# Attention with a gated mixture of experts: early fetches of y into three row buffers, probabilities scaled before PV, residual added by TensorE

### What is the reference?

```python
xn = _layernorm(x, axis=-1)
# _L0_attn_ref(xn): residual = xn; the input is normalised once more, with gamma and beta
scores = jnp.einsum('bsk,btk->bst', q, k) * scale      # causal mask, then softmax
out = (attn @ v) @ o_proj
s = out + residual
# _L0_ffn_ref(xn): the 6 best experts of each token, and a shared expert
y = jnp.einsum('tei,ehi->teh', h, experts_w2)
routed_out = jnp.einsum('teh,te->th', y, combine)
g = _silu(routed_out + shared_out)
x = x + s * g
```

### What was edited?

Four things are changed together.

- POOL begins the fetches of y while the last pairs run: 4 once pairs 0 to 29 are stored, 4 more once pair 30 is, then the first 4 of batch 1, and the rest when pair 31 is stored. For that `finish`, which computes each token's rows and weights, runs twice per step in the first half of the pairs instead of once per step in all of them. The indices are read straight from `y_row`, without the copy to `yi_sb`, and the weights from `weight`.
- There are three row buffers instead of two; a buffer is fetched into again when its batch has been combined.
- ACT multiplies the probabilities by the inverse row sums before PE transposes them, PE adds the residual with a multiplication by the identity into the same bank, and ACT copies the result out. DVE's `attended` goes.
- The loop over batches is unrolled; the last batch is combined, closed and stored in two halves.

```diff
-        yg = [room(0, 2 * K * H)... for _ in range(2)]
+        ring = [gathered(1), gathered(0)]
...
+        ring.append(gathered(0))
...
@@ pool
-            pool.wait_ge(fin_done, 1)
-            pool.wait_ge(rounds_done, 1)
...
-                    pool.tensor_copy(yi_sb[i][:], y_row[:, bass.ds(2 * (2 * j + i), 2), :]).then_inc(yi_ready[i], 1)
...
+            pool.wait_ge(fin_step, 6 * NT)
+            for c in range(2):
+                pool.wait_ge(y_stored[c], 16 * (E // 4 - 1))
+            pool.sem_inc(gathers_begun, 1)
+            gather_ks(0, range(0, 2), yg_first, E // 2 - 2)
+
+            pool.wait_ge(y_stored[0], 16 * (E // 4))
+            pool.sem_inc(gathers_begun, 1)
+            gather_ks(0, range(2, 4), yg_first, E // 2 - 1)
...
+            gather_ks(1, range(0, 2), yg_first, E // 2 - 2)
+
+            pool.wait_ge(y_stored[1], 16 * (E // 4))
+            pool.sem_inc(gathers_begun, 1)
+            gather_ks(0, range(4, K), yg_rest)
+            gather_ks(1, range(2, K), yg_rest)
+            for b in range(2, NB):
+                if b >= RING:
+                    pool.wait_ge(combined, b - RING + 1)
...
@@ act
+            def scale_probs(b):
+                act.wait_ge(inv_ready, b + 1)
+                act.activation(probs[:, 0:P], probs[:, 0:P], ACT.Copy, scale=row_inv[:, 0:1])
+                act.activation(probs[:, P:3 * P], probs[:, P:3 * P], ACT.Copy, scale=row_inv[:, 1:2]).then_inc(scaled_ready, 1)
+
+            def att_evac(b):
+                act.wait_ge(pv_done, b + 1)
+                if b:
+                    act.wait_ge(final_step, 2 * b - 1)
+                act.copy(att, bank[6][:]).then_inc(pv_read, 1)
...
@@ vector
-            def attended(b):
-
-                dve.wait_ge(pv_done, b + 1)
-                for s in range(2):
-                    ins = dve.scalar_tensor_tensor(out=att[:, s * H:(s + 1) * H], in0=bank[6][:, s * H:(s + 1) * H],
-                                                   scalar=row_inv[:, s:s + 1],
-                                                   in1=xn_all[:, bass.ds(2 * b + s, 1), :].rearrange("p o d -> p (o d)"),
-                                                   op0=ALU.mult, op1=ALU.add)
-                ins.then_inc(pv_read, 1)
...
+                if b:
+                    combine(b - 1, range(0, 4))
                 hidden_here(1)
...
+            combine_last(0, range(K))
+            final(NB - 1, NB - 1, slice(0, H), 1)
+            combine_last(1, range(K))
+            final(NB - 1, NB, slice(H, 2 * H), 1)
...
@@ tensor
-                pe.wait_ge(probs_ready, b + 1)
+                pe.wait_ge(scaled_ready, b + 1)
...
+                for s in range(2):
+                    half = bank[6][:, s * H:(s + 1) * H]
+                    pe.matmul(half, ident[:], xn_all[:, 2 * b + s, :], start=True, stop=False)
+                    for v in range(s + 1):
+                        ins = pe.matmul(half, probs_t[:, (s + v) * P:(s + v + 1) * P], vo[:, v, :], start=False, stop=v == s)
+                ins.then_inc(pv_done, 1)
```

More of the change, by code:

```diff
@@ L52, in gated_moe_attention @@
     SW = [min(P, SI - m * P) for m in range(SC)]
-    LATE = 4
+    RING = 3
+    FIRST = [8, 4] + [K] * (NB - 2)
+    LAST = 2
+    REST = [2 * K - n for n in FIRST[:-1]] + [K - LAST]
     GROUPS, GT = 4, NT // 4
-    AHEAD = 6
     RA = 16
@@ L212, in gated_moe_attention @@
         row_inv = sb("row_inv", [2])
-        yi_sb = [sb(f"yi_sb{i}", [2, 8], U32) for i in range(2)]
-        wk_sb = sb("wk_sb", [2, 8])
+        yi_sb = sb("yi_sb", [8], U32)
+        wk_sb = sb("wk_sb", [8])
         x_in = [sem(f"x_in{g}") for g in range(GROUPS)]
@@ L244, in gated_moe_attention @@
         stats2_step, var2_ready, rstd2_step, shift2_ready = (sem(n) for n in ("stats2_step", "var2_ready", "rstd2_step", "shift2_ready"))
-        yi_ready, yg_in, yg_late, combined = sems("yi_ready"), sems("yg_in"), sems("yg_late"), sems("combined")
+        yg_first, yg_rest = ([sem(f"{n}{i}") for i in range(RING)] for n in ("yg_first", "yg_rest"))
+        yg_last = [sem("yg_last")] * RING
+        combined = sem("combined")
         z_ready, zt_done, zt_ready = sem("z_ready"), sem("zt_done"), sem("zt_ready")
@@ L277, in rounds @@
                         again(r)
+                if eng is nc.gpsimd:
+                    eng.wait_ge(rounds_done, 1)
+                    eng.sem_inc(gathers_begun, 1)
         def repeat(eng, r, count, body):
@@ L286, in repeat, with so_far @@
                 body(j)
[L288 to L297, removed]
+        def so_far(rows, b):
+            return sum(rows[b % RING:b + 1:RING])
         def in_extra(b):
-            return isinstance(b, int) and b in (0, NB - 1)
+            return b in (0, NB - 1)
         @block.sync
@@ L370, in _ @@
             first_weights(0)
-            for i in range(2):
-                sp.sem_inc(out_stored[i], 16)
             rounds(sp, experts, again)
             sp.sem_inc(rounds_done, 1)
[L376 to L380, removed]
+            for b in range(NB):
+                for s in range(2):
+                    sp.wait_ge(out_ready, 2 * b + s + 1)
+                    sp.dma_start(out_tiles[:, 2 * b + s, :], out_sb[b % 2][:, s * H:(s + 1) * H]).then_inc(out_stored[b % 2], 16)
             for i in range(2):
-                sp.wait_ge(out_stored[i], 16 * (NB // 2 + 1))
+                sp.wait_ge(out_stored[i], 16 * NB)
             sp.wait_ge(xn_stored, 16 * GROUPS)
@@ L464, in experts @@
                     for e in range(E):
+                        if e == E - 8:
+                            rstd2_of()
                         gather_x(e // 2 % 2, e % 2, e // 4, lambda h: slot_token[:, h, e:e + 1])
@@ L523, in _, with rstd2_of @@
-            repeat(pool, 0, NB // 2, two_batches)
+            def rstd2_of():
+                pool.wait_ge(var2_ready, 1)
+                pool.tensor_scalar(var_eps[:], mean_var2[:, :, 1], EPS, None, ALU.add).then_inc(rstd2_step, 1)
+                pool.tensor_scalar(minus_mean[:], mean_var2[:, :, 0], -1.0, None, ALU.mult).then_inc(rstd2_step, 1)
+                pool.wait_ge(rstd2_step, 2)
+                pool.tensor_tensor(rstd2[:], var_eps[:], minus_half[:], ALU.pow).then_inc(rstd2_step, 1)
+                pool.wait_ge(rstd2_step, 3)
+                pool.tensor_tensor(shift2[:], minus_mean[:], rstd2[:], ALU.mult).then_inc(shift2_ready, 1)
@@ new lines, in gather_y, with gather_ks @@
+            def gather_y(b, s, k, landed, pairs=E // 2):
+                pool.indirect_dma_start(ring[b % RING][:, s, k, :], None, y_rows[0:pairs * 2 * SLOTS, :],
+                                        bass.IndirectOffsetOnAxis(ap=y_row[:, 2 * b + s, k:k + 1], axis=0)).then_inc(landed[b % RING], 16)
+            def gather_ks(b, ks, landed, pairs=E // 2):
+                for k in ks:
+                    for s in range(2):
+                        gather_y(b, s, k, landed, pairs)
+            rounds(pool, experts, again)
@@ new lines, in _ @@
+            pool.wait_ge(fin_step, 6 * NT)
[6 more added lines that the diff above has]
+            gather_ks(0, range(2, 4), yg_first, E // 2 - 1)
+            for i in range(2):
+                for c in range(2):
+                    pool.wait_ge(xg_t_done[c][i], E // 4)
+                pool.wait_ge(hid_ready[i], E // 2)
@@ L526, in exps @@
+            for k in range(K):
+                gather_y(NB - 1, 0, k, yg_first)
+            for k in range(K):
+                gather_y(NB - 1, 1, k, yg_rest if k < K - LAST else yg_last)
         def exps(act, g):
@@ L645, in vo_evac, with ffn_tanh, last_tanh, batch @@
                 act.copy(vo.rearrange("p s d -> p (s d)"), bank[2][:]).then_inc(vo_ready, 1)
-            def ffn_tanh(b, i, n):
-                act.wait_ge(combined[i], n + 1)
+            def ffn_tanh(b):
+                act.wait_ge(combined, b + 1)
                 act.activation(ffn_th, ffn.rearrange("p s d -> p (s d)"), ACT.Tanh, scale=0.5).then_inc(ffn_th_ready, 1)
-            def batch(b, i, n):
-                first, last = (isinstance(b, int) and b == v for v in (0, NB - 1))
+            def scale_probs(b):
[7 more added lines that the diff above has]
+                act.copy(att, bank[6][:]).then_inc(pv_read, 1)
+            def last_tanh(s):
+                act.wait_ge(combined, NB + s)
+                act.activation(ffn_th[:, s * H:(s + 1) * H], ffn[:, s, :], ACT.Tanh, scale=0.5).then_inc(ffn_th_ready, 1)
+            def batch(b):
+                first, last = (b == v for v in (0, NB - 1))
                 act.wait_ge(bias_ready, b + 1)
@@ L667, in batch @@
                         gate_tanh(b + 1, c, m, bank[4 + c])
+                    if m == 0:
+                        scale_probs(b)
                 act.wait_ge(pt_done, b + 1)
                 act.copy(probs_t, bank[0][:, 0:3 * P]).then_inc(pt_ready, 1)
-                if not (isinstance(b, int) and b >= NB - 2):
+                if b:
+                    att_evac(b - 1)
```

(133 more changed lines are left out.)

82 lines of the change are left out of this document (26 added, 56 removed).

### What did one profiled run look like?

The page is one execution under the profiler, slowest core; times in us unless marked ns, Lnnn a source line. Parts: engine busy times, 40 slices in busy tenths (PEclk is TensorE's granted clock), DMA queues, the critical chain, the costliest instruction groups (busy, mean ns, idle before and its releaser), DMA issues.

```text
span 446.2 us, 7884 instructions
## 1 busy us (share of the span) xinstructions
PE 375.8 (84%) x2129; PEld 288.7 (65%) x2129; DVE 281.1 (63%) x932; ACT 152.6 (34%) x308; POOL 252.4 (57%) x289
## 2 busy tenths in 40 slices
PE   0995677999999999999999999967999999895120
PEld 0885565777776776776776777645888888684010
DVE  4689971466566665586565566641578968767625
ACT  2668542332332332331331332313534542341100
POOL 4432417755555555555556556027778777777771
PEclk9996998999999999999999999988999999999555
DMA  8561003588888888888878887323333333343331
GB/s 272 208 184 41 1 1 107 168 275 255 267 268 254 271 261 259 267 268 253 273 259 261 261 274 229 132 109 107 96 98 95 93 118 108 91 122 114 94 118 59
DMA packets 44535, 77.98 MB, mean 175 GB/s; under 512 B 6656, under 2 KB 32992, under 8 KB 44512
## 3 DMA queue, kind: packets, MB, share of 16 engines
q1 hardware_dynamic: 33056, 47.23, 32.4%
q0 software_dynamic: 10752, 29.37, 22.2%
q10 hardware_dynamic: 704, 1.12, 0.7%
HBM read 56.72 MB, written 20.97 MB: 174 GB/s over the span
## 4 chain that ended last, share of the span: by engine, by line
PE 61%; issue 13%; POOL 12%; DVE 9%; DMA 4%; ACT 1%; POOLq 0%; DVEq 0%; ACTq 0%
PE bank L1203 14%; PE bank L1218 12%; POOL space_a L519 10%; PE bank L1223 8%; PE bank L1192 7%; PE bank L1206 7%; PE bank L1138 3%; DMA space_a<-y_rows,yi_sb 2%; PE bank L1148 2%; DVE space_b L989 2%; PE bank L1117 2%; PE bank L1299 2%; DVE space_b L767 1%; DVE space_a L769 1%; PE bank L1308 1%
## 5 line engine op out<-in xcount | busy, mean ns | idle before, releaser
L449 POOL DMA_INDIRECT space_a<-xn_rows,slot_token x128 | 121.5, 949 | 99.9 <-PE bank L1192 53.1
L519 POOL DMA_INDIRECT space_a<-y_rows,yi_sb x96 | 104.2, 1086 | 33.9 <-issue 26.8
L598 ACT ACTIVATE space_a<-bank 128x512 f32<-128x512 f32 x64 | 34.7, 595 | 148.3 <-PE bank L1206 148.3
L822 DVE COPY space_a<-bank 128x512 f32<-128x512 f32 x64 | 41.2, 686 | 52.2 <-PE bank L1223 52.2
L1203 PE MATMUL bank<-space_a,w_sb 128*128 128x256 f32 x256 | 64.9, 397 | 0.0
L1218 PE MATMUL bank<-w_sb,space_a 128*128 128x256 f32 x256 | 60.7, 380 | 0.9 <-DVE space_a L822 0.9
L815 DVE SCALAR_TENSOR_TENSOR space_a<-space_a,bank 128x512 f32<-128x512 f32 x64 | 41.0, 681 | 31.6 <-ACT space_a L598 31.5
L1203 PEld LDWEIGHTS bank<-space_a,w_sb 128*128 128x128 f32 x256 | 47.1, 194 | 15.3 <-issue 9.9
L1218 PEld LDWEIGHTS bank<-w_sb,space_a 128*128 128x128 f32 x256 | 46.1, 190 | 6.6 <-issue 1.6
L989 DVE SCALAR_TENSOR_TENSOR space_b<-space_a,wk_sb,space_b 128x256 f32<-128x256 f32 x92 | 38.5, 477 | 15.7 <-DMA space_a<-y_rows,yi_sb 15.7
L1138 PE MATMUL bank<-xn_t,up_sb 128*128 128x256 f32 (+3 forms) x192 | 44.7, 382 | 0.0
(11 more groups left out here) (144 smaller groups left out, 483.6 us busy)
## 6 DMA issues: line engine op xcount, KB each, us to landing
y_rows<-space_a SPq DMA_DIRECT2D x32, 512.0 KB, 4.1
w_sb<-in_w_t SPq DMA_DIRECT2D x32, 352.0 KB, 4.4
w_sb<-in_w_main SPq DMA_DIRECT2D x32, 256.0 KB
w2r_sb<-in_w_rest SPq DMA_DIRECT2D x64, 48.0 KB
x_all<-in_x_rows SPq DMA_DIRECT2D x4, 512.0 KB, 9.3
xn_rows<-xn_all SPq DMA_DIRECT2D x4, 512.0 KB, 3.1
space_a<-xn_rows,slot_token POOLq DMA_INDIRECT x128
out_rows<-space_b SPq DMA_DIRECT2D x8, 256.0 KB, 2.3
```

Of the source, the lines that this page charges most:

```text
L449: pool.indirect_dma_start(xg[c][i][:, h, :], None, xn_rows, bass.IndirectOffsetOnAxis(ap=index(h), axis=0)).then_inc(xg_in[c][i], 16)
L519: pool.indirect_dma_start(yg[i][:, s, k, :], None, y_rows, bass.IndirectOffsetOnAxis(ap=yi_sb[i][:, s, k:k + 1], axis=0)).then_inc(yg_in[i ...
L822: dve.tensor_copy(y_sb[c][:, :, i, :], bank[4 + i][:].rearrange("p (s d) -> p s d", s=2)).then_inc(y_ready[i], 1)
```

### How long did it take before?

| | us |
|---|---|
| Time, median of 3 runs | 447.65 (446.49 to 447.78) |
| The profiled execution's own time | 448.21 |
| Its span in the profile | 446.2 |
| PE busy | 375.8 (84%) |
| DVE busy | 281.1 (63%) |
| POOL busy | 252.4 (57%) |
| ACT busy | 152.6 (34%) |

### Faster or slower?

Change in run time: -2.4%.

The changed kernel takes 436.33 us (435.57 to 437.99), the kernel before 447.71 us in the same comparison: a ratio of 0.9757, with a 95% interval of 0.9721 to 0.9792, so 11 us less. The profiled execution took 435.57 us, with a span of 433.8.

What follows compares the result with a forecast made beforehand. POOL's queue of fetches was taken to bound the batches; with it started earlier, PE's six batches end at 409.7 us and DVE closes at about 433, making a time of 434.5 us, between 428.5 and 440.

Steps and rivals of the forecast that it cites:

- first step: Batches in the kernel before: POOL's queue of fetches bounds them at 1.43 us per fetch; PE, 14.7 us per batch, isn't the limit.
- nearly idle after 400 us: End of the kernel before: PE was said to have almost no work after 400 us.
- the queue would start near 289: POOL's fetches: first 4 start near 289 us; the last one, at 1.25 to 1.4 us each, between 410 and 424.
- the early start: End of the pairs: first 4 fetches near 289 us, the other 92 nearly without a break from about 295.
- The index copies: POOL's queue in the batches: the copies of indices go; no separate size was given.
- the third buffer: POOL's queue in the batches: a third buffer keeps POOL from waiting for `combine`; no separate size was given.
- two identity multiplications: PE in each batch: two of 0.42 us each are added, so a batch takes 15.6 us.
- scaling and copying by ACT: ACT in the batches: this work should hide behind PE.
- its six batches: PE after the pairs: PE sets the pace, and six batches from 316 us end at 409.7.
- DVE would close the kernel: After PE's batches: softmax and waits 3 us, 24 additions 12, closing batches 6 and 7 about 6, last store 2.6.
- just covered: End of the kernel: the last fetch, landing 3.06 us after its start, at 427 us at most, holds nothing up.
- The way to the other side: Pairs and batches: two `finish` per step cost PE 1 us in 16 pairs, softmax to PV 1 us per batch; about 455 us.

### Why was the prediction right, and where its steps were off?

The main cause of the gain: fetching one batch's rows took POOL longer than PE needed to compute a batch, and the change made the queue quick enough that PE and DVE set the end instead. Before, POOL took 16.9 to 18.7 us from one batch's first fetch to the next one's (15.9 for the first batch), PE 14.7 when nothing held it up. After, from the fourth batch on, both take 15.57 us, and POOL's rows show no wait for a buffer or an index. Twelve fetches that nothing lengthens would take POOL 15.0 us; three of each twelve are lengthened while DVE works on rows in SBUF, by 0.57 us in all. From the end of the pairs to the end of the kernel the span fell from 153.2 to 141.1 us. The largest part of the quickening that was isolated is the copies of the indices: with them gone (and the additions in runs of four, which alone gave 446.56 us) the kernel before took 439.11 us, with two buffers and no fetch before the last store. Each copy and the wait for it had widened the gap between two fetches from 0.3 to about 1.1 us, which makes 5.9 us in the seven gaps, and the lengthening of the fetches fell by another 1.4 us.

- The prediction's first step, that the queue of fetches bounds the batches, and that neither a lighter DVE nor a heavier PE matters while it does: right. The kernel before with only the new attention output took 448.99 us. Only "nearly idle after 400 us" says too much of PE: it was busy for 7.9 of the 20 us up to 420, and for 3.8 of the 26 after.
- That the queue would start near 289 and its last fetch between 410 and 424 us: right, 288.5 and 412.5. But the prediction put the early start first, and it bought nothing. With no fetch before the last store the changed kernel took 436.12 us, against 436.33: the last fetch then started at 424.7 us, just early enough. The index copies, which have half a sentence in the prediction, counted for more: with them gone as well, the kernel before fell from 446.56 to 439.11 us.
- That the third buffer keeps POOL from waiting: true, and worth at most 1.4 us. With two buffers POOL waited 11 us for one, once; the kernel took 437.77 us, and the same 141.1 us from the end of the pairs on.
- That two identity multiplications make a batch 15.6 us on PE: measured 15.57.
- That scaling and copying by ACT would hide behind PE: this step failed in the first batch, which has no shared expert to hide them. There ACT scaled the probabilities (308.3 to 309.1 us) before it turned to what PE waited for. The shared expert in the batch after it began at 319.28 us instead of 316.04, from where the prediction counts its six batches: about 1.1 us by this, 0.9 by the first batch's identity multiplications, and 1.3 because the first multiplications after a wait ran slowly for longer. The last part isn't the change's for the most part: from the end of the pairs to the first softmax the changed kernel took 12.9 us (12.2 to 12.9 with a part taken away) and the kernel before 11.3, but three other kernels with the old code up to there took 12.4 to 12.5.
- That DVE would close the kernel in about 23 us: mis-sized, measured 20.9. The 2.4 us too many here cancel most of the 3.2 us too few above. So it's partly luck that the sum, 434.5, came within 2 us of 436.33.
- That the last fetch would be "just covered": it had some 14 us to spare (landed about 3 us after 412.5, added at 429.7).
- The way to the other side, PE losing time in the pairs because `finish` runs twice per step: it didn't happen, the pairs ended at 292.7 us against 293.0 before, where 16 us were feared. (The losses named there, 16 times 1 us and 8 times 1 us, add up to 458.5 us with the 434.5, not to 455.)
- What the prediction didn't see: the new attention output isn't part of the gain. Taken out of the changed kernel, it leaves 434.82 us, with an interval that overlaps the changed kernel's. It takes two passes of 0.4 us from DVE and gives PE 0.87 us per batch, and both engines are near their limit: 15.41 us per batch one way, bound by DVE, 15.57 the other way, bound by PE.

Open: the 3 us between 439.11 and 436.33 us aren't split among three buffers, early start, unrolled DVE and the end in halves. Each of the first two could be taken away from the changed kernel alone without loss; both together weren't. The copies were taken away only together with the runs of four. And why DVE's work lengthened the changed kernel's fetches by 4.1 us in all, with runs of four additions like those that made it 11.7 us in the kernel before, is settled only in part. The rows show that the queue falls into step with the batches. In one batch after the other, fetches are lengthened at the same places of DVE's work: 3 by 0.57 us together in the changed kernel, where 12 fetches begin in each batch's 15.57 us, and 4 by 1.4 us together in the kernel before with runs of four and no copies, where 11 begin in 15.2 us. What decides at which number a kernel settles wasn't tested.

### What carries over to other kernels?

When a queue of equal pieces paces a stage, count everything that each round of it does besides the pieces: here a copy of indices and the wait for it, 0.8 us per batch in the trace beside 12 fetches of 1.25 us, were the largest piece that was found, 7.5 us of the kernel's time. Then count how many pieces begin in the time of one round: 9, 10 and 11 of the 12 needed meant falling behind, however much each step had gained. Once the queue keeps up, an earlier start and more buffers give slack, not time, so ask first when the consumer will read the last piece. And work moved from one engine to another is only worth what the second engine has to spare: at 15.4 us against 15.6 it had nothing.

### What did the runs show of the hardware?

A fetch begins 1.25 us after the one before it (0.95 us busy, 0.30 in between), but some take longer while DVE adds rows. In the eight traces 25 fetches took over 1.5 us (1.59 to 3.23). Every one of them began inside a run of back-to-back additions and ended 0.81 to 0.84 us after it. For the kernel before, the timeline shows:

```profile
324.39 2.45 DVE L989 SCALAR_TENSOR_TENSOR space_b<-space_a,wk_sb,space_b 128x256 f32<-128x256 f32 x6
...
324.94 2.72 POOL L519 DMA_INDIRECT space_a<-y_rows,yi_sb  x1 [0.30 <-issue]
```

The run ends at 326.84 and the fetch at 327.66. An addition reads two operands from SBUF, a fetch its indices. The Trainium skill, in "SBUF — State Buffer", section "Who interferes with whom", says that a DVE instruction with two SBUF inputs contends with a GpSimd instruction that reads SBUF. These rows agree with it, but it can't be the whole account: in the changed kernel, the timeline also has a fetch inside such a run that took 0.95 us.

```profile
343.38 1.67 DVE L1020 SCALAR_TENSOR_TENSOR space_b<-space_a,weight,space_b 128x256 f32<-128x256 f32 x4
...
343.81 0.95 POOL L505 DMA_INDIRECT space_b<-y_rows,y_row  x1 [0.30 <-issue]
```

PE's granted clock drops after a wait. In the changed kernel the clock stood at 1.00 in the window from 292 to 294 us; then PE sat idle for 3.3 us before 296 us, and the windows from there show the clock (the figure before DMA share and GB/s):

```profile
298.00:300.00 2.00, 2.00 (x5) 1.55 (x6) 0.00 (x0) 0.64 (x2) 1.59 (x2) 0.50 0.37 104
300.00:302.00 2.00, 2.00 (x6) 1.60 (x5) 0.00 (x0) 0.47 (x1) 1.39 (x3) 0.50 0.34 105
302.00:304.00 2.00, 2.00 (x7) 1.61 (x7) 0.00 (x0) 0.12 (x1) 1.70 (x2) 0.66 0.45 123
304.00:306.00 2.00, 1.51 (x9) 1.03 (x8) 0.39 (x1) 0.59 (x1) 1.39 (x3) 1.00 0.24 74
```

0.50 is 1.2 GHz, and it lasted until the window from 302 to 304 us. In the kernel before, after a wait of 2.8 us, the window from 300 to 302 already stood at 0.69. That is the 1.3 us by which batch 0's scores came later. It isn't the length of the wait or the change alone: in the kernel before with the additions in runs of four, which is the same code up to there, the wait was 2.8 us as well, and the window from 300 to 302 stood at 0.50. Why the clock comes back sooner in one execution than in another, the traces don't tell.
